# Attention rows: in ten of 32 steps the mask of unpicked edges is formed and both masks are multiplied side by side

## The chip, the cores and the metric

One core of a Trainium2 chip runs the whole program. The metric is device time in microseconds (us) of one execution, the median of three: 2342.22 us for the kernel before (2338.67 to 2346.37). The granted clock of TensorE (PE) is given as a share of its full speed.

## The reference

A network over 4096 nodes of 128 features with a sparse 4096x4096 adjacency `adj`: a filtered graph convolution, a mixture of experts, a graph attention layer, and a second mixture of experts. The change is about the attention layer:

```python
node_feats = (x @ W.T + b).reshape(num_nodes, num_heads, half)      # 8 heads of 16
attn_logits = leaky_relu(logit_parent[:, None, :] + logit_child[None, :, :], 0.2)
attn_logits = where(abs(adj)[..., None] != 0.0, attn_logits, 0.0)   # no edge: logit 0, not minus infinity
attn_probs = softmax(attn_logits, axis=1)
out = einsum('ijh,jhc->ihc', attn_probs, node_feats)
```

The exponential of a leaky ReLU of a sum of two numbers is one of two products, one factor of the row and one of the column; which of them holds depends on whether the sum is above zero. So the kernel sums, for each row i and head, a vector v_j over the edges on one side of that threshold (the picked edges) and a vector z_j over those on the other (edges, but not picked). A column without an edge has weight 1, so the plain features of those columns are summed too (the holes).

## The kernel before, in words

The layer has a stage "nodes" (L1054 to L1240), which makes the factors, and a stage "rows" (L1276 to L1648), which does the sums. In "nodes", `attn_vz` gets for each column tile of 128 nodes and each pair of heads the weights of the later matmuls: v of the even head, z of the even head, z of the odd head, v of the odd head, 51 columns each (`PART`: 17 columns in three bfloat16 parts), 204 in all. GpSimd (POOL) does one reduction there (L1174).

"rows" goes over 4 chunks of 1024 rows (`ROWS`), in each over 4 pairs of heads (`PAIRS`; g is the pair in the chunk, n the pair in all, 0 to 15), and in each pair over 32 steps (`TILES`; j), one per column tile. Masks are one byte per edge, read as fp8: the edges (2.0 or 0, from the first stage, L379) lie in `rows_edges`, 1024 rows wide. A step does:

- ScalarE (ACT), L1507: the raw mask "above the threshold" of one head, 128x1024, into one of six buffers of `rows_picked` (`RING`). By `act_heads` (L1264) it does both heads in one step of four, and otherwise the even head. VectorE (DVE) compares for the other head (L1548), one step ahead.
- DVE, L1616: picked = raw AND edges, for both heads at once, 128x512 words.
- PE, L1453: four matmuls of 102 columns by 512 rows (two heads, two halves of the rows), which add v and z over the picked edges into the four banks of `rows_sel_ps`.
- PE, L1429: two matmuls of 102 columns, which add z of both heads over all edges into `rows_pair_ps`. They are made for the tile two steps ahead (`LEAD`); step 0 makes those of three tiles. z over the unpicked edges is later had as the difference.
- PE, L1442: in 16 tiles of a pair (two in step 0, then one in each even step up to 28) three matmuls over the holes; DVE makes the masks of holes four tiles at a time (L1539, an XOR with a constant).

The order of each engine's queue is written out by hand. PE takes in step j: the pair matmuls of tile j+2, hole matmuls, a wait for `picked_ready`, the four matmuls. ACT and DVE may write buffer j once PE has done step j-6 (`step_mm`).

At the end of a pair ACT waits for the last pair matmul (in step 29) and copies `rows_pair_ps` (L1483), then makes the masks of steps 0 and 1 of the next pair. In step 1 of the next pair DVE multiplies the four banks of `rows_sel_ps` by row factors into `rows_sums` (L1560, `take_sums`), and PE's first four matmuls of the new pair wait for that, each for its bank. ACT makes two row factors after it (L1474). Once per two pairs of heads (g == 2, and g == 0 of the next chunk) PE does twelve fp32 matmuls that gather heads into `rows_mix_ps` (L1410, in steps 5 to 10 and 13 to 18, `GATHER`); ACT and DVE copy each half's result out in the steps of `TAKE` (L1262: 12 and 20; L1497, L1566). DVE finishes the rows of the chunk before in steps 21 to 30 of g == 0 and 3 to 12 of g == 1, ten parts each (`finish`, L1569), one per step. SyncE (SP) loads edges and factors, released by `step_mm`, `picked_ready` and others.

For comparison the first stage has matmuls whose output is 32 partitions wide: L307 issues four, for partitions 0, 32, 64 and 96 of one bank, after four of full width (L302); and the layer norm's L142 has outputs 8 partitions wide, between full-width ones (L137). An fp32 matmul of the program is two instructions on PE there.

## Time and profile before

| | |
|---|---|
| median of three executions | 2342.22 us (2338.67 to 2346.37) |
| the profiled execution | 2340.91 us |
| its span, first to last instruction | 2339.1 us |
| mean granted clock of PE in it | 0.886 |
| stage "rows", first to last L1453 | 916.2 to 1868.1 us |
| busy in the span | PE 77%, DVE 60%, ACT 54%, POOL 15% |

Busy time of PE counts each matmul from its start to its modelled end, and these overlap; so a stream of matmuls is read by the distance of their starts. "Idle" is the time of an engine just before an instruction, and what ended it stands behind the arrow.

### The profile page before, as it was taken

The numbers are of one execution on the slowest core, as the hardware profiler recorded it, in microseconds if no ns is written. First come the engines' busy times: TensorE is split into PE (matmuls) and PEld (weight loads), VectorE is DVE, ScalarE is ACT, GpSimd is POOL, SyncE is SP. The second block draws the span as 40 slices with busy tenths as digits, with TensorE's granted clock in tenths as the row PEclk, the third lists the DMA queues.
The fourth block names the chain that finished last, engine by engine and source line by source line (L and its number), as shares of the span: only waits on it lengthen the run. The fifth ranks groups of instructions, "written<-read, shape, count | busy, mean of one in ns | idle before, by whom it ended". The sixth has DMA issues, their size and how long they took to land. (4 is left out here: it accounts for less than half of the span.)

```text
span 2339.1 us, 22136 instructions
## 1 busy us (share of the span) xinstructions
PE 1812.0 (77%) x7213; PEld 1011.0 (43%) x7213; DVE 1412.7 (60%) x2061; ACT 1267.1 (54%) x1527; POOL 344.3 (15%) x340
## 2 busy tenths in 40 slices
PE   7899977628884644999999999999999947028883
PEld 2433323526662222555545554555455414026652
DVE  2888872615553267767687677867786733116663
ACT  2344432626661267878777786868687703014441
POOL 0000002562442000000000000000000003543433
PEclk7999996769996766999999999999999966559996
DMA  5799954424654215101210031003000033225545
GB/s 215 234 316 312 313 190 179 172 72 134 198 188 126 80 74 183 62 19 38 89 41 23 28 99 41 23 11 116 23 26 34 1 131 152 107 60 173 184 158 149
DMA packets 136448, 279.25 MB, mean 119 GB/s; under 512 B 17113, under 2 KB 95577, under 8 KB 116761
## 3 DMA queue, kind: packets, MB, share of 16 engines
q1 hardware_dynamic: 126362, 257.36, 32.7%
q0 software_dynamic: 9984, 20.60, 2.5%
q8 instruction: 56, 0.92, 0.2%
q14 instruction: 46, 0.38, 0.0%
HBM read 209.66 MB, written 80.50 MB: 124 GB/s over the span
## 5 line engine op out<-in xcount | busy, mean ns | idle before, releaser
L1507 ACT ACTIVATE rows_picked<-rows_u,rows_big_gap 128x1024 fp8e4<-128x1024 f32 x640 | 682.8, 1137 | 45.0 <-PE rows_sel_ps L1453 29.4
L1453 PE MATMUL rows_sel_ps<-rows_picked,attn_vz 128*102 128x512 fp8e4 x2048 | 535.8, 383 | 32.1 <-DVE rows_sums L1560 20.4
L1616 DVE TENSOR_TENSOR rows_picked<-rows_picked,rows_edges 128x512 int32<-128x512 int32 x512 | 347.1, 685 | 115.2 <-ACT rows_picked L1507 99.3
L1453 PEld LDWEIGHTS rows_sel_ps<-rows_picked,attn_vz 128*102 128x102 bf16 x2048 | 256.1, 126 | 246.8 <-DVE rows_picked L1616 42.1
L1429 PE MATMUL rows_pair_ps<-rows_edges,attn_vz 128*102 128x512 fp8e4 x1024 | 303.2, 383 | 53.8 <-DMA rows_edges<-edge_bytes 53.8
L1548 DVE TENSOR_SCALAR rows_picked<-rows_u,attn_gap 128x1024 fp8e4<-128x1024 f32 x384 | 285.4, 743 | 44.9 <-PE rows_sel_ps L1453 42.6
L302 PE MATMUL graph_feat_ps<-graph_sim,graph_g 128*128 128x512 f32 x512 | 236.9, 606 | 11.1 <-ACT graph_sim L334 11.1
L616 POOL IOTA route_rank_i<- 128x256 int32 x2 | 0.9, 444 | 1524.6 <-issue 1132.6
L946 POOL DMA_INDIRECT sums<-ffn_y_rows,ffn_taken x184 | 177.1, 962 | 268.4 <-DVE ffn_y_rows L985 225.4
L1429 PEld LDWEIGHTS rows_pair_ps<-rows_edges,attn_vz 128*102 128x102 bf16 x1024 | 131.2, 128 | 177.4 <-issue 103.7
L1442 PE MATMUL rows_hole_ps<-rows_holes,attn_feats 128*128 128x512 fp8e4 x768 | 205.1, 379 | 0.0
L334 ACT ACTIVATE graph_sim<-graph_sim 128x2048 f32<-128x2048 f32 x64 | 122.3, 1911 | 150.1 <-DVE graph_sim L376 150.1
L961 DVE TENSOR_TENSOR ffn_hid_low<-ffn_hid,ffn_hid_high 128x512 fp32r<-128x512 f32 (+1 forms) x193 | 130.3, 689 | 99.4 <-ACT ffn_hid_high L910 97.3
L376 DVE SCALAR_TENSOR_TENSOR graph_sim<-graph_adj 128x2048 f32<-128x2048 f32 x64 | 146.7, 2292 | 35.7 <-PE graph_feat_ps L302 34.4
L856 PE MATMUL ffn_up_ps<-ffn_x_high,ffn_wts 128*128 128x512 f32 (+1 forms) x460 | 161.3, 408 | 4.2 <-DVE ffn_hid L998 3.1
L302 PEld LDWEIGHTS graph_feat_ps<-graph_sim,graph_g 128*128 128x128 f32 x512 | 92.6, 191 | 123.8 <-issue 122.9
L829 PE MATMUL ffn_xt_ps<-ffn_ident,ffn_taken 128*128 128x128 f32 x184 | 29.1, 282 | 138.5 <-DMA ffn_taken<-ffn_slots 137.0
L910 ACT CAST ffn_hid_high<-ffn_hid 128x512 fp32r<-128x512 f32 (+1 forms) x193 | 116.0, 620 | 5.7 <-DVE ffn_hid L998 5.6
L906 ACT CAST ffn_x_high<-ffn_xt_ps 128x512 fp32r<-128x512 f32 x46 | 26.9, 585 | 169.3 <-PE ffn_xt_ps L829 169.3
L926 ACT ACTIVATE ffn_hid<-ffn_up_ps,ffn_bias 128x512 f32<-128x512 f32 x124 | 84.0, 692 | 54.9 <-PE ffn_up_ps L856 54.5
L955 DVE TENSOR_TENSOR ffn_x_low<-ffn_xt_ps,ffn_x_high 128x512 fp32r<-128x512 f32 x46 | 31.3, 680 | 134.6 <-ACT ffn_x_high L906 134.6
L1442 PEld LDWEIGHTS rows_hole_ps<-rows_holes,attn_feats 128*128 128x128 bf16 x768 | 75.2, 98 | 84.7 <-issue 1.6
(201 smaller groups left out, 2200.6 us busy)
## 6 DMA issues: line engine op xcount, KB each, us to landing
graph_adj<-adj SPq DMA_DIRECT2D x64, 1024.0 KB, 7.8
ffn_wts<-ffn_pack SPq DMA_DIRECT2D x23, 1066.0 KB, 5.3
ffn_wts<-ffn_pack SPq DMA_DIRECT2D x23, 1024.0 KB, 4.9
edge_bytes<-graph_edges SPq DMA_DIRECT2D x64, 256.0 KB, 7.9
rows_edges<-edge_bytes SPq DMA_DIRECT2D x64, 256.0 KB, 3.3
rows_u<-u_rows SPq DMA_DIRECT2D x16, 1024.0 KB, 4.6
ffn_slots<-spare_rows SPq DMA_DIRECT2D x2, 5980.0 KB, 24.2
ffn_taken<-ffn_slots SPq DMA_DIRECT2D x46, 260.0 KB, 5.6
```

Of the source, the lines that this page charges most:

```text
L302: last = nc.tensor.matmul(feat_ps[:, cc, :], g[:, j, :], sim[:, k % 2, u, :], start=j == 0, stop=j == TILES - 1)
L334: nc.scalar.activation(sim[:, k % 2, :, :], sim[:, k % 2, :, :], ACT.Tanh).then_inc(sim_ready, 1)
L376: nc.vector.scalar_tensor_tensor(out=sim[:, k % 2, :, :], in0=adj[:, k % RING, :, :], scalar=0.0, in1=adj[:, k % RING, :, :], op0=ALU.max, ...
L856: last = nc.tensor.matmul(up_ps[0:widths[b], n % UP_RING, i, :], weight(q, w)[:, at:at + widths[b]], x_part[m][:, q % 2, :], start=k == 0, ...
L946: nc.gpsimd.indirect_dma_start(sums, bass.IndirectOffsetOnAxis(taken[:, r % ROWS_RING, k, P:P + 1], 0), y_rows[:, r % Y_RING, k, :], None) ...
L961: nc.vector.tensor_tensor(hid_part[1][at], hid[at], hid_part[0][at], ALU.subtract).then_inc(low_ready, 1)
L1429: last = nc.tensor.matmul(pair_ps[0:2 * PART, hf, :], vz[:, tile, g, PART:3 * PART], mask(edges[:, tile, hf * (WORDS // 2):(hf + 1) * (WOR ...
L1442: last = nc.tensor.matmul(hole_ps[:, :], feats[:, tile, part, :], mask(holes[:, unit % 2, tile % QUAD, :]), start=tile == 0 and part == 0, ...
L1453: last = nc.tensor.matmul(sel_ps[0:2 * PART, i, hf, :], vz[:, j, g, i * 2 * PART:(i + 1) * 2 * PART], mask(picked[:, (n * TILES + j) % RIN ...
L1507: last = nc.scalar.activation(mask(picked[:, (n * TILES + j) % RING, i, :]), u[:, g % 2, i, :], ACT.Relu, bias=big_gap[:, j, h:h + 1], sca ...
L1548: nc.vector.tensor_scalar(mask(picked[:, (n * TILES + j) % RING, i, :]), u[:, g % 2, i, :], gap[:, j, h:h + 1], 2.0, ALU.is_lt, ALU.mult, ...
L1616: nc.vector.tensor_tensor(picked[:, (n * TILES + j) % RING, :, :], picked[:, (n * TILES + j) % RING, :, :], edges[:, j:j + 1, :].broadcast ...
```

## The change

The weights are laid out anew: v of the even head at 0, z of the even head at 64, z of the odd head at 115, v of the odd head at 179 of 230 columns, with 13 columns of zeros after the first and third part, which POOL writes at the start of "nodes". The ordinary four matmuls of a step are 115 columns wide in place of 102. In the ten steps j = 2, 5, ..., 29 (`split`):

- the two all-edges matmuls of that tile are left out;
- DVE makes, after the picked mask, a mask of the edges not picked, picked XOR edges (both heads at once), into one of two buffers `others`;
- each of the four matmuls becomes two of 51 columns, one writing partitions 0 to 50, the other 64 to 114 of the same bank: the v part with the picked mask, the z part with the mask of the others.

Edges are now -2.0 in place of 2.0, so that the z part has the same sign in both kinds of step, and constants follow. ACT makes both heads' masks in every third step (11 of 32) in place of every fourth (8). The copies of the gathered halves move from steps 12 and 20 to 16 and 24. Three [128,128] buffers move into the scope of "nodes".

```diff
-                    nc.vector.tensor_scalar(counts[0:1, cs], count_ps[0:1, cc, :], -0.5, float(N),
+                    nc.vector.tensor_scalar(counts[0:1, cs], count_ps[0:1, cc, :], 0.5, float(N),
...
-                        nc.vector.tensor_scalar(edges[:, k % RING, :, :].bitcast(FP8), adj[:, k % RING, :, :], 0.0, 2.0,
+                        nc.vector.tensor_scalar(edges[:, k % RING, :, :].bitcast(FP8), adj[:, k % RING, :, :], 0.0, -2.0,
...
-    PAIR = 4 * PART
+    HALF = P // 2
+    SUMS = HALF + PART
+    PAIR = 2 * SUMS
...
-            KINDS = ((w_v, 0, 0), (w_z, 0, PART), (w_z, 1, 2 * PART), (w_v, 1, 3 * PART))
+            KINDS = ((w_v, 0, 0), (w_z, 0, HALF), (w_z, 1, SUMS), (w_v, 1, SUMS + HALF))
...
+                    for at in (PART, SUMS + PART):
+                        nc.gpsimd.memset(vz[:, :, :, at:at + HALF - PART], 0.0).then_inc(gaps_zero, 1)
                     pool.wait_ge(step, 2)
...
-        ONES = 0x40404040
+        ABSENT = 0xC0C0C0C0 - (1 << 32)
+        SPLIT = TILES // 3
+        SPLIT_RING = 2
...
-        TAKE = {12: 0, 20: 1}
+        TAKE = {16: 0, 24: 1}
...
-            return (0,) if j % 4 else (0, 1)
+            return (0,) if j % 3 else (0, 1)
...
+        def split(j):
+
+            return j % 3 == 2
...
-                        rhs = sums[0:2 * PART, k, half, :] if k < 4 else zsums[0:2 * PART, k - 4, half, :]
-                        last = nc.tensor.matmul(mix_ps[:, :], gw[0:2 * PART, side, k, :], rhs,
+                        rhs = sums[0:SUMS, k, half, :] if k < 4 else zsums[0:2 * PART, k - 4, half, :]
+                        rows = SUMS if k < 4 else 2 * PART
+                        last = nc.tensor.matmul(mix_ps[:, :], gw[0:rows, side, k, :], rhs,
...
-                                    for hf in range(2):
+                                    for hf in () if split(tile) else range(2):
                                         last = nc.tensor.matmul(
-                                            pair_ps[0:2 * PART, hf, :], vz[:, tile, g, PART:3 * PART],
+                                            pair_ps[0:2 * PART, hf, :], vz[:, tile, g, HALF:HALF + 2 * PART],
...
                                 pe.wait_ge(picked_ready, n * TILES + (j + 1))
+                                if split(j):
+                                    pe.wait_ge(others_ready, n * SPLIT + j // 3 + 1)
...
-                                        last = nc.tensor.matmul(
-                                            sel_ps[0:2 * PART, i, hf, :],
-                                            vz[:, j, g, i * 2 * PART:(i + 1) * 2 * PART],
-                                            mask(picked[:, (n * TILES + j) % RING, i, hf * (WORDS // 2):(hf + 1) * (WORDS // 2)]),
-                                            start=first, stop=final_)
+                                        cols = slice(hf * (WORDS // 2), (hf + 1) * (WORDS // 2))
+                                        chosen = picked[:, (n * TILES + j) % RING, i, cols]
+                                        if split(j):
+                                            for part in range(2):
+                                                last = nc.tensor.matmul(
+                                                    sel_ps[part * HALF:part * HALF + PART, i, hf, :],
+                                                    vz[:, j, g, i * SUMS + part * HALF:i * SUMS + part * HALF + PART],
+                                                    mask(others_of(n, j)[:, i, cols] if part != i else chosen),
+                                                    start=False, stop=False)
+                                        else:
+                                            last = nc.tensor.matmul(sel_ps[0:SUMS, i, hf, :], vz[:, j, g, i * SUMS:(i + 1) * SUMS], mask(chosen),
+                                                                    start=first, stop=final_)
...
-                                sums[0:2 * PART, g % 2 * 2 + i // 2, i % 2, :], sel_ps[0:2 * PART, i // 2, i % 2, :],
-                                rho[0:2 * PART, i % 2, :], ALU.mult).then_inc(sums_ready, 1)
+                                sums[0:SUMS, g % 2 * 2 + i // 2, i % 2, :], sel_ps[0:SUMS, i // 2, i % 2, :],
+                                rho[0:SUMS, i % 2, :], ALU.mult).then_inc(sums_ready, 1)
...
+                                if split(j):
+                                    dve.wait_ge(picked_ready, n * TILES + (j + 1))
+                                    nc.vector.tensor_tensor(
+                                        others_of(n, j), picked[:, (n * TILES + j) % RING, :, :],
+                                        edges[:, j:j + 1, :].broadcast_to([P, 2, WORDS]),
+                                        ALU.bitwise_xor).then_inc(others_ready, 1)
```

## Rows read from the trace of the kernel before

**Rows 1.** The page: span, and busy time of the engines.
```profile
span 2339.1 us, 22136 instructions
PE 1812.0 (77%) x7213; PEld 1011.0 (43%) x7213; DVE 1412.7 (60%) x2061; ACT 1267.1 (54%) x1527; POOL 344.3 (15%) x340
```

**Rows 2.** Windows: the whole stage, then pairs n = 3, 4, 5; PE, loads, DVE, ACT, POOL, clock, DMA.
```profile
916.00:1870.00 954.00, 921.60 (x3996) 491.50 (x3996) 697.70 (x1094) 741.62 (x740) 0.00 (x0) 0.99 0.15 48
1089.50:1143.80 54.30, 52.59 (x240) 28.84 (x240) 40.62 (x65) 46.48 (x47) 0.00 (x0) 1.00 0.33 97
1143.80:1212.10 68.30, 65.38 (x264) 33.54 (x265) 49.36 (x77) 46.95 (x48) 0.00 (x0) 0.98 0.14 50
1212.10:1267.70 55.60, 53.16 (x242) 28.44 (x240) 47.23 (x75) 46.49 (x47) 0.00 (x0) 1.00 0.07 25
```

**Rows 3.** Timeline of PE in steady state: start, length, line, count.
```profile
1250.42 1.03 PE L1453 MATMUL rows_sel_ps<-rows_picked,attn_vz 128*102 128x512 fp8e4 x4
1251.28 0.59 PE L1429 MATMUL rows_pair_ps<-rows_edges,attn_vz 128*102 128x512 fp8e4 x2
```

**Rows 4.** What PE waited for in the stage: total us, times, longest.
```profile
PE rows_sel_ps L1453 <- DVE rows_sums L1560: 20.4, 42, 1.0
PE rows_sel_ps L1453 <- DVE rows_picked L1616: 9.9, 19, 1.4
```

**Rows 5.** Timeline of all engines where pair n = 6 goes over into n = 7.
```profile
1325.61 0.59 PE L1429 MATMUL rows_pair_ps<-rows_edges,attn_vz 128*102 128x512 fp8e4 x2
1326.24 1.01 ACT L1483 COPY rows_zsums<-rows_pair_ps 102x1024 f32<-102x1024 f32 x1 [1.29 <-PE rows_pair_ps L1429]
1331.36 1.29 DVE L1560 TENSOR_TENSOR rows_sums<-rows_sel_ps,rows_rho 102x512 f32<-102x512 f32 x2
1332.19 0.92 PE L1453 MATMUL rows_sel_ps<-rows_picked,attn_vz 128*102 128x512 fp8e4 x2 [0.81 <-DVE rows_sums L1560]
1333.32 5.29 ACT L1507 ACTIVATE rows_picked<-rows_u,rows_big_gap 128x1024 fp8e4<-128x1024 f32 x5
1333.58 0.42 PE L1453 MATMUL rows_sel_ps<-rows_picked,attn_vz 128*102 128x512 fp8e4 x1 [0.46 <-DVE rows_sums L1560]
```

**Rows 6.** Timelines of PE and its loads: 32-wide outputs between full-width matmuls.
```profile
153.42 1.45 PE L302 MATMUL graph_feat_ps<-graph_sim,graph_g 128*128 128x512 f32 x3
154.80 0.40 PE L307 MATMUL graph_count_ps<-graph_edges,graph_ones 128*32 128x512 fp8e4 x4
155.13 0.30 PEld L302 LDWEIGHTS graph_feat_ps<-graph_sim,graph_g 128*128 128x128 f32 x2 [0.23 <-issue]
```

**Rows 7.** Timelines of PE and its loads: 8-wide outputs one after another (norm0).
```profile
20.26 2.74 PE L142 MATMUL norm_var_ps<-norm_square,norm_into_row 128*8 128x512 f32 x6
20.69 0.09 PEld L142 LDWEIGHTS norm_var_ps<-norm_square,norm_into_row 128*8 128x8 f32 x1 [0.34 <-issue]
```

**Rows 8.** Timeline of DVE and PE in pair n = 4, from the second copy on.
```profile
1187.31 0.69 DVE L1566 COPY rows_total<-rows_mix_ps 64x512 f32<-64x512 f32 x1 [6.23 <-PE rows_mix_ps L1410]
1192.71 0.68 DVE L1616 TENSOR_TENSOR rows_picked<-rows_picked,rows_edges 128x512 int32<-128x512 int32 x1
1193.31 0.68 DVE L1584 SCALAR_TENSOR_TENSOR rows_rest<-rows_rest,rows_scale 128x512 f32<-128x512 f32 x1
1193.91 0.74 DVE L1548 TENSOR_SCALAR rows_picked<-rows_u,attn_gap 128x1024 fp8e4<-128x1024 f32 x1
1194.58 0.68 DVE L1616 TENSOR_TENSOR rows_picked<-rows_picked,rows_edges 128x512 int32<-128x512 int32 x1
1205.55 1.07 PE L1453 MATMUL rows_sel_ps<-rows_picked,attn_vz 128*102 128x512 fp8e4 x4 [0.87 <-DVE rows_picked L1616]
```

**Rows 9.** Timeline of DVE: an operation that waits for the one before it.
```profile
23.04 0.68 DVE L174 TENSOR_SCALAR norm_rstd<-norm_var_ps 8x512 f32<-8x512 f32 x1 [1.99 <-PE norm_var_ps L142]
23.75 3.34 DVE L176 RECIPROCAL norm_rstd<-norm_rstd 8x512 f32<-8x512 f32 x1
```

**Rows 10.** The group on POOL in that stretch: busy us, mean ns, idle before.
```profile
L1174 POOL PARTITION_ALL_REDUCE attn_cmax<-nodes_top x1 | 0.4, 397 | 103.3 <-DVE nodes_top L1204 103.3
```

More of the change, by code:

```diff
@@ L1047, in attention @@
         cmax_col = s.sbuf("cmax_col", [P, 1])
-        wt, parent_block = s.sbuf("wt", [P, P]), s.sbuf("parent_block", [P, P])
         bcol, acol, pcol = s.sbuf("bcol", [P, 1]), s.sbuf("acol", [P, 1]), s.sbuf("pcol", [P, 1])
         heads8 = s.sbuf("heads8", [P, HEADS])
-        blocks = s.sbuf("blocks", [P, P])
         with Scope(nc, "nodes") as t:
@@ L1058, in attention @@
             ident = t.sbuf("ident", [P, P])
+            wt, parent_block, blocks = (t.sbuf(n, [P, P]) for n in ("wt", "parent_block", "blocks"))
             child8 = t.sbuf("child8", [P, HEADS])
@@ L1076, in attention @@
             feat_cast, feat_rest = t.sem("feat_cast"), t.sem("feat_rest")
-            cast = t.sem("cast")
+            cast, gaps_zero = t.sem("cast"), t.sem("gaps_zero")
             left = t.sem("left")
@@ L1261, in attention @@
         GATHER = {**{5 + k: (0, k) for k in range(6)}, **{13 + k: (1, k) for k in range(6)}}
-        TAKE = {12: 0, 20: 1}
+        TAKE = {16: 0, 24: 1}
         def act_heads(j):
-            return (0,) if j % 4 else (0, 1)
+            return (0,) if j % 3 else (0, 1)
         def compared(j):
-            return j - j // 4
+            return j - j // 3
+        def split(j):
+            return j % 3 == 2
         def finished(m, part):
@@ L1281, in attention @@
             picked = t.sbuf("picked", [P, RING, 2, WORDS], I32)
+            others = t.sbuf("others", [P, SPLIT_RING, 2, WORDS], I32)
             holes = t.sbuf("holes", [P, 2, QUAD, WORDS // 2], I32)
@@ L1299, in attention @@
             absent_in = [t.sem(f"absent_in{i}") for i in range(2)]
-            raw_ready, cmp_ready, picked_ready, step_mm = map(
-                t.sem, ("raw_ready", "cmp_ready", "picked_ready", "step_mm"))
+            raw_ready, cmp_ready, picked_ready, others_ready, step_mm = map(
+                t.sem, ("raw_ready", "cmp_ready", "picked_ready", "others_ready", "step_mm"))
             holes_ready, holes_used, hole_taken = map(t.sem, ("holes_ready", "holes_used", "hole_taken"))
@@ L1316, in each_chunk, with others_of @@
                 after(ROWS)
+            def others_of(n, j):
+                return others[:, (n * SPLIT + j // 3) % SPLIT_RING, :, :]
             def mask(words):
@@ L1540, in make_holes @@
                             holes[:, unit % 2, :, :], edges[:, tile:tile + QUAD, hf * (WORDS // 2):(hf + 1) * (WORDS // 2)],
-                            ONES, None, ALU.bitwise_xor).then_inc(holes_ready, 1)
+                            ABSENT, None, ALU.bitwise_xor).then_inc(holes_ready, 1)
                     def compare(n, g, j):
@@ L1614, in run @@
                                 dve.wait_ge(raw_ready, n * TILES + (j + 1))
-                                dve.wait_ge(cmp_ready, n * compared(TILES) + compared(j))
+                                dve.wait_ge(cmp_ready, n * compared(TILES - 1) + compared(j))
                                 nc.vector.tensor_tensor(
@@ L1712 @@
                     gather_w[r, side, h, to] = -1.0 if h % 2 else 1.0
-                    gather_w[PART + r, side, h, to] = 1.0 if h % 2 else -1.0
-                    gather_w[h % 2 * PART + r, side, 4 + h // 2, to] = 1.0
+                    gather_w[P // 2 + r, side, h, to] = 1.0 if h % 2 else -1.0
+                    gather_w[h % 2 * PART + r, side, 4 + h // 2, to] = -1.0
     scales = np.zeros((P, 2), np.float32)
     scales[0:PART, 0] = -0.8
-    scales[PART:2 * PART, 1] = -0.8
+    scales[P // 2:P // 2 + PART, 1] = -0.8
     def pad_rows(w, rows):
```

## The prediction

> **What bounds the kernel now.** The page first [rows 1]: PE is busy 77% of the span, far ahead of the others, but that is a mean over stages. So next the windows of the "rows" stage, 954 us of the 2339 [rows 2]: PE is busy 922 us of it, ACT 742, DVE 698, at a granted clock of 0.99, which is the upper level (2.4 GHz). Busy PE proves little, as matmuls overlap, so I read the distance of starts: four matmuls of 1.03 us in all, and the next group 0.86 us after the first began, 0.216 us each, and no idle time between [rows 3]; one alone lasts 0.379 us. Pair n = 3 has 240 matmuls, 240 x 0.216 = 51.8 us of its 54.3 us [rows 2]. What PE waits for in the whole stage is 30 us [rows 4], two thirds of it at the changes of pair. So the stage is bound by the number of PE's slots, and a slot saved is worth 0.216 us, unless it lies in front of a wait that ends at the same moment all the same. The other two engines are not far below: in pair 3 ACT is busy 46.5 of 54.3 us and DVE 40.6 [rows 2].
>
> **Slots removed.** Ten tiles of 32 lose two matmuls each, 20 per pair, 320 in the 16 pairs. Those of tile 2 stand in step 0, ahead of the wait for the sums. That wait is set elsewhere: the last pair matmul starts at 1325.83 and lets ACT copy at 1326.24; two steps' masks follow, DVE's sums begin at 1331.36, and PE, idle 0.81 us by then, gets its first bank at 1332.19 [rows 5]. With two matmuls fewer it waits 0.43 us longer. So 18 per pair count: 16 x 18 x 0.216 = **-62.2 us**.
>
> **The eight half-width matmuls.** Do two of them share a slot, and what does it cost to enter and leave that form? The stage does not show it, the first stage does, with four outputs of 32 partitions: four matmuls together last 0.40 us, as long as one alone [rows 6]. So outputs on different partitions do run at the same time, and I take four slots for eight halves, as many as before. The next pair's weights must load while this one streams. Rows 7 show that for one column group: six matmuls for the same 8 partitions within 2.74 us, 0.43 us apart, with the load at 20.69 hidden. The second half starts some ns after the first, and its load is then not fully hidden; an exposed load of 102 columns makes a matmul 0.42 in place of 0.379 us [rows 5], so one of 51 columns costs about 0.02 us, once per step, not per pair of halves: 144 x 0.02 = **+2.9 us** (between 0 and 0.04 each).
>
> **Entering and leaving.** The three full matmuls end at 153.42 + 1.45 = 154.87, and the narrow ones start at 154.80; these end at 155.20, and the next full load starts at 155.13 [rows 6]. Both times the start is 0.07 us before the end of the one before, where in the stream it is 0.379 - 0.216 = 0.163 us before. So each change of form costs 0.093 us, and its first load is exposed: 0.02 us for 51 columns, 0.045 for 115 (0.04 for 102). In all 0.113 + 0.138 = 0.25 us a split step. The tenth, step 29, lies behind the last pair matmul and before the wait for the sums, covered by the 0.43 us of above; if that cover goes it is 4 us more. So 144 x 0.25 = **+36.0 us**. The ends for this price are 0 (halves and full width overlap as any two) and 0.39 (each change waits for the full 0.163, with the same loads). I take the middle, measured on just such a change, though beside fp32 matmuls.
>
> The Trainium skill, "TensorEngine Tiling (Array Packing)", Key Properties, says that a change of tiling mode drains TensorE; by a complete drain the sum would be some 20 us higher, while rows 6 show the start before the end.
>
> **DVE.** It issues the next operation 0.60 us after an AND starts and 0.67 after a compare [rows 8]. The XOR needs the AND before it complete; such a pair starts 0.71 apart instead of 0.60 [rows 9]. So each XOR adds 0.60 + 0.11 = 0.71, ten a pair 7.1 us, less three compares (2.0): 40.6 + 5.1 = 45.7 us. The queue behind the XOR holds the next compare, which PE needs a step later. **ACT** gets three masks more, 1.04 us each (five in 5.29, the last 1.14) [rows 5]: 46.5 + 3.1 = 49.6 us. PE's pair becomes 54.3 - 3.9 + 2.3 + 0.2 = 52.9 us. Both stay below it, ACT at 94%. From 1333.3, where ACT resumes, it has 39 masks to do, 40.6 us, and one row factor, before PE's holes of step 28, which come 188 slots, nine changes of form and 1.1 us later, 44 us. The cover is thin but there, and the six buffers carry it. Taken as 0.
>
> **The finishing parts.** Ten DVE parts in two pairs of each later chunk, some 7 us per ten (DVE is busy 6.6 us longer in pair 5 than in pair 3 [rows 2]). In n = 4 DVE first waits 6.2 us for the copy in step 20, which throws away its lead, and then PE waits for masks, 0.87 us at once [rows 8]. Pair 4 is 14.0 us longer than pair 3 [rows 2]; its 24 gathering instructions at 0.43 us [rows 7] are 10.3 of that, so some 3.7 us are such waits. With the copy at step 24 there is no such wait; but DVE needs some 20.8 us for ten steps with parts (7.0, ten ANDs, seven compares, three XORs, the copy), PE 14.6 (64 slots, three changes of form), and a lead of five steps is worth 7 to 8: little remains, -3 a chunk. In g == 1 the parts follow the sums with no lead: before 1.3 us lost (pair 5 against pair 3) [rows 2], now three or four XORs more against a PE that is faster, +3. Three chunks: about **0**, between -9 and +12.
>
> **Nothing for:** 115 in place of 102 columns (loads hidden); DVE operations on 115 partitions (not longer, their free size is the same); two memsets on POOL at the start of "nodes", where POOL is idle 103 us before its reduction [rows 10]; two more semaphores to clear. SP's loads wait for the same steps. Their price is bounded by 0 and 1 us together.
>
> **Sum.** -62.2 + 36.0 + 2.9 = -23.3. Against the profiled execution's own 2340.9 us (1.3 below the median) that gives 2317.6, so **2318 us**, likely 2306 to 2332.
>
> **Rivals.** (1) *Slower: the loads of the halves are exposed.* If a load into a half of the array can't be made while that half streams, each of the three later pairs of halves pays what the first pays, 0.113: 144 x 3 x 0.113 = +49, so 2367 us. It decides from 0.16 us per split step upwards, the net gain of a step (23.3/144). For it: no row has two column groups alternating. Against: rows 7, where the load goes in behind a running matmul of the same columns. The Trainium skill, "TensorE: Matmul & The Clock Gate", Part 3 (row/col tiling), has it that a load overlaps running matmuls only where the row group differs, and these halves share all rows; rows 7 and rows 3 speak against that. Chance 0.10. (2) *The placement does not act:* 51-wide outputs are done one after another, four slots more, 144 x 4 x 0.216 = +124, so 2442. Against it rows 6. Chance 0.04. (3) *No change:* either a change of form costs the full wait (+20), or ACT at 94% and DVE lose their lead and the saved 1.4 us per pair come back as waits for masks (+23): 2338 to 2342. For it: the thin cover. Chance 0.13. (4) *Cheaper changes:* the measured ones stand beside fp32; at half the price -41, so 2300. Chance 0.08. The forecast keeps 0.65.
>
> **How the numbers follow.** A measurement of this kernel tells some 0.3% from no change, 7 us. Faster: 0.65 + 0.08, with a little of each at the edge, 0.74. Same 0.11. Slower 0.15, with the upper end of (3). The range: from 2297 (under case 4) to 2350 (over case 3), leaving out (1), (2) and the far ends.
>
> **What would show it.** L1429's matmuls fall from 1024 to 704. In the split steps eight L1453-like matmuls come in four pairs, some ns apart in a pair, 0.22 us from pair to pair; 0.43 in place of 0.22 is (2), 0.33 is (1). The first pair begins 0.07 us before the end of the matmul ahead; so does the load after it. Pair n = 3 lasts 52.9 us. ACT's copy no longer waits 6 to 8 us for the gather. PE's waits for `rows_picked` stay near 10 us; at 30 or more it is (3). The stage's granted clock stays at 0.99; a fall would make the forecast wrong by a cause that I don't price.

## The result and the profile after

The changed kernel takes 2332.73 us (median of ten executions, 2325.51 to 2339.49) against 2342.8 (2337.7 to 2347.66): ratio 0.9953, 95% interval 0.9936 to 0.997. That is 10 us faster where 24 were forecast: within the stated range, but less than half the size. The profiled execution took 2335.98 us. Every ratio compares executions in the chip's fast state; the one slow execution of all runs (2985.67 us, in experiment 11) is left out.

The windows of the stage and of pairs 3, 4, 5 and 11; columns as in [rows 2]:

```profile
916.00:1862.00 946.00, 907.99 (x4328) 429.35 (x4328) 777.25 (x1207) 796.87 (x788) 0.00 (x0) 0.98 0.15 51
1090.30:1144.50 54.20, 52.46 (x262) 25.12 (x261) 45.68 (x71) 49.12 (x50) 0.00 (x0) 0.97 0.29 88
1144.50:1207.70 63.20, 61.30 (x285) 28.94 (x284) 54.23 (x83) 50.99 (x51) 0.00 (x0) 1.00 0.17 59
1207.70:1265.10 57.40, 51.99 (x261) 24.17 (x260) 52.03 (x81) 49.40 (x50) 0.00 (x0) 1.00 0.08 28
1569.50:1622.00 52.50, 50.76 (x262) 24.49 (x261) 45.34 (x71) 48.57 (x50) 0.00 (x0) 1.00 0.30 91
```

Pairs 3 and 11 do the same work. Pair 11 lasts 52.5 us, near the 52.9 of the prediction; pair 3 lasts 54.2, as long as before, and its clock column says 0.97. DVE is busy 45.7 us, as worked out, and ACT 49.1 where 49.6 were. Pair 4 is 5.1 us shorter than before, pair 5 is 1.8 longer.

A split step, on PE:

```profile
1252.53 0.59 PE L1444 MATMUL rows_pair_ps<-rows_edges,attn_vz 128*102 128x512 fp8e4 x2
1253.06 0.40 PE L1474 MATMUL rows_sel_ps<-rows_picked,attn_vz 128*51 128x512 fp8e4 x1
1253.06 0.40 PE L1474 MATMUL rows_sel_ps<-rows_others,attn_vz 128*51 128x512 fp8e4 x1
1253.29 0.38 PE L1474 MATMUL rows_sel_ps<-rows_picked,attn_vz 128*51 128x512 fp8e4 x1
...
1253.73 0.38 PE L1474 MATMUL rows_sel_ps<-rows_picked,attn_vz 128*51 128x512 fp8e4 x1
1254.04 0.82 PE L1457 MATMUL rows_hole_ps<-rows_holes,attn_feats 128*128 128x512 fp8e4 x3
```

The first two halves start together and last 0.40 us, the next pair follows 0.23 us later, the last starts at 1253.73: four slots for eight halves. The first half starts 0.07 us before the end of the matmul ahead (1252.53 + 0.59 = 1253.12), and the full-width one at 1254.04 0.07 us before the end of the last half (1254.11). All of this is [rows 6] over again.

The same place as [rows 5], where pair 6 goes over into pair 7:

```profile
1329.86 1.03 PE L1444 MATMUL rows_pair_ps<-rows_edges,attn_vz 128*102 128x512 fp8e4 x4
1330.72 1.46 PE L1457 MATMUL rows_hole_ps<-rows_holes,attn_feats 128*128 128x512 fp8e4 x6
1333.17 0.93 PE L1480 MATMUL rows_sel_ps<-rows_picked,attn_vz 128*115 128x512 fp8e4 x2 [0.98 <-DVE rows_sums L1584]
1334.56 0.42 PE L1480 MATMUL rows_sel_ps<-rows_picked,attn_vz 128*115 128x512 fp8e4 x1 [0.46 <-DVE rows_sums L1584]
1335.17 0.68 PE L1480 MATMUL rows_sel_ps<-rows_picked,attn_vz 128*115 128x512 fp8e4 x1 [0.19 <-DVE rows_sums L1584]
1335.64 1.06 PE L1444 MATMUL rows_pair_ps<-rows_edges,attn_vz 128*102 128x512 fp8e4 x2
1336.49 1.91 PE L1480 MATMUL rows_sel_ps<-rows_picked,attn_vz 128*115 128x512 fp8e4 x4
```

PE now idles 0.98 us ahead of the first bank where it was 0.81. That is 0.17 us more and not 0.43, since the changes of form in step 29 (0.26 us) fall into the same wait: from the last all-edges matmul to the first matmul behind the sums it takes 6.37 us here in both kernels. And behind the sums every matmul is slow: four from 1336.49 take 1.91 us in place of 1.03, 0.43 us from start to start. The windows around it show why, in the last column but two:

```profile
1333.00:1335.00 2.00, 1.25 (x3) 0.38 (x3) 1.81 (x4) 1.94 (x3) 0.00 (x0) 1.00 0.00 0
1335.10:1338.50 3.40, 3.33 (x8) 1.78 (x9) 3.02 (x7) 3.40 (x5) 0.00 (x0) 0.50 0.84 308
1338.50:1342.00 3.50, 3.50 (x20) 1.53 (x19) 3.46 (x6) 3.50 (x5) 0.00 (x0) 1.00 0.00 0
```

The granted clock is 0.50, TensorE's lower level (1.2 GHz), for 3.4 us, in which PE issues 8 matmuls in place of some 16: 1.7 us lost. Such a drop stands behind the sums of nine of the fifteen changes of pair; in the kernel before behind four. One of the four, from the trace of before, at the start of pair 4:

```profile
1145.60:1149.00 3.40, 3.21 (x9) 1.63 (x9) 3.05 (x6) 3.40 (x4) 0.00 (x0) 0.50 0.86 316
```

At three of the fifteen changes, into pairs 5, 9 and 13, the kernel before has no pause ahead of the first bank: PE comes late, after waits for masks while DVE makes the finishing parts, and goes on without idle time. The changed kernel has 0.86 us there. The change into pair 5, before and after:

```profile
1210.82 1.46 PE L1442 MATMUL rows_hole_ps<-rows_holes,attn_feats 128*128 128x512 fp8e4 x6
1212.12 0.66 PE L1453 MATMUL rows_sel_ps<-rows_picked,attn_vz 128*102 128x512 fp8e4 x2
```

```profile
1210.92 0.93 PE L1480 MATMUL rows_sel_ps<-rows_picked,attn_vz 128*115 128x512 fp8e4 x2 [0.86 <-DVE rows_sums L1584]
```

In the stage's first pair the upper level comes 9.3 us after the first matmul, before it came after 2.7.

**Where the time went**, from the distances of starts in both traces (stage from first to last of its matmuls up to `rows_sel_ps`: 957.8 us before, 945.6 after):

| | before | after | difference |
|---|---|---|---|
| slots left out, 320 x 0.216 | | | -69.1 |
| lost in step 0 of the 16 pairs (waits for the sums; 3.9 of the difference in the three changes that had no pause) | 34.8 | 41.2 | +6.4 |
| changes of form, 160 split steps x 0.256 | 0 | 41.0 | +41.0 |
| waits for masks in the pairs with g == 0, finishing | 9.6 | 0.2 | -9.4 |
| the same, g == 1 | 4.5 | 13.4 | +8.9 |
| lower clock in steps 1 and 2, four and nine drops (step 2's changes of form are counted above) | 5.8 | 14.1 | +8.3 |
| lower clock at the start of the stage's first pair | 1.4 | 3.6 | +2.2 |
| sum | | | -11.7 (measured -12.2) |

The profiled execution's span is only 4.9 us shorter since its stage began 5.5 us later, at 916.2 us in place of 910.7. In the profiled executions of all fourteen kernels below it began between 912.6 and 917.5, of those that leave the kernel before almost as it is too, so that is the one early execution of before and no effect of the change.

### The profile page after: what moved, and what is told of

Read it like the earlier page. It is cut to its first block and busy times, and to the rows that moved or that the text cites. A ratio compares the mean times of both kernels' runs of the same rounds, so it can differ in the third digit from the quotient of the medians.

```text
span 2334.2 us, 23108 instructions
## 1 busy us (share of the span) xinstructions
PE 1800.3 (77%) x7533; PEld 950.6 (41%) x7533; DVE 1493.1 (64%) x2173; ACT 1319.9 (57%) x1575; POOL 347.6 (15%) x342
## 5 line engine op out<-in xcount | busy, mean ns | idle before, releaser
L1531 ACT ACTIVATE rows_picked<-rows_u,rows_big_gap 128x1024 fp8e4<-128x1024 f32 x688 | 736.5, 1137 | 88.5 <-PE rows_sel_ps L1480 39.2
L1480 PE MATMUL rows_sel_ps<-rows_picked,attn_vz 128*115 128x512 fp8e4 x1408 | 383.5, 392 | 33.2 <-DVE rows_sums L1584 24.9
L1572 DVE TENSOR_SCALAR rows_picked<-rows_u,attn_gap 128x1024 fp8e4<-128x1024 f32 x336 | 250.6, 746 | 72.9 <-PE rows_sel_ps L1480 44.4
L1480 PEld LDWEIGHTS rows_sel_ps<-rows_picked,attn_vz 128*115 128x115 bf16 x1408 | 181.6, 135 | 207.1 <-DVE rows_picked L1640 53.5
L1444 PE MATMUL rows_pair_ps<-rows_edges,attn_vz 128*102 128x512 fp8e4 x704 | 214.5, 391 | 53.9 <-DMA rows_edges<-edge_bytes 53.9
L1474 PE MATMUL rows_sel_ps<-rows_picked,attn_vz 128*51 128x512 fp8e4 x640 | 168.0, 384 | 4.4 <-DVE rows_others L1646 4.2
L1474 PE MATMUL rows_sel_ps<-rows_others,attn_vz 128*51 128x512 fp8e4 x640 | 166.7, 384 | 0.0
L1444 PEld LDWEIGHTS rows_pair_ps<-rows_edges,attn_vz 128*102 128x102 bf16 x704 | 91.0, 129 | 138.8 <-issue 91.0
```

The lines of the kernel that those rows point to most:

```text
L1444: last = nc.tensor.matmul(pair_ps[0:2 * PART, hf, :], vz[:, tile, g, HALF:HALF + 2 * PART], mask(edges[:, tile, hf * (WORDS // 2):(hf + 1) ...
L1474: last = nc.tensor.matmul(sel_ps[part * HALF:part * HALF + PART, i, hf, :], vz[:, j, g, i * SUMS + part * HALF:i * SUMS + part * HALF + PART],
L1480: last = nc.tensor.matmul(sel_ps[0:SUMS, i, hf, :], vz[:, j, g, i * SUMS:(i + 1) * SUMS], mask(chosen), start=first, stop=final_)
L1531: last = nc.scalar.activation(mask(picked[:, (n * TILES + j) % RING, i, :]), u[:, g % 2, i, :], ACT.Relu, bias=big_gap[:, j, h:h + 1], sca ...
L1572: nc.vector.tensor_scalar(mask(picked[:, (n * TILES + j) % RING, i, :]), u[:, g % 2, i, :], gap[:, j, h:h + 1], 2.0, ALU.is_lt, ALU.mult, ...
```

## The experiments

**Theory 1**: the two removed matmuls of step 0 lengthened a pause that was already there, and this longer pause brings the drops of the clock. **Theory 2**: the drops are chance or come from the half-width form. Every ratio is against the kernel before on the same chip. A "drop" is one counted in the profiled execution in the pairs.

### 1. The pause filled with unused matmuls (e1_fill2)

```diff
+                                if first:
+                                    for _ in range(2):
+                                        nc.tensor.matmul(mix_ps[:, :], feats[:, 0, 0, :],
+                                                         mask(edges[:, 0, 0:WORDS // 2]), start=True, stop=True)
                                 pe.wait_ge(picked_ready, n * TILES + (j + 1))
```

> The changed kernel with two more full-width matmuls in step 0 of each pair, ahead of the wait for the masks, into a bank that is free then (their result is used by nothing): they fill the 0.43 us that the removed all-edges matmuls of tile 2 left. Theory 1 (the longer pause ahead of the sums drops TensorE's clock to its lower level in the first steps of most pairs, nine pairs against four before, 1.7 us each): the drops fall back to four or so and the time falls by 5 to 9 us against the changed kernel although PE does more, ratio to before some 0.992. Theory 2 (the drops are chance or come from the half-width form; what is missing of the gain went into waits for masks): the same number of drops and the same time as the changed kernel, ratio 0.9955, within 3 us.

Measured: 2322.96 us, ratio 0.9908 (0.9894 to 0.9923), two drops. More work on PE, 10 us less time than the changed kernel. The timeline of pair 7:

```profile
1326.64 0.59 PE L1465 MATMUL rows_mix_ps<-rows_edges,attn_feats 128*128 128x512 fp8e4 x2
1327.79 0.93 PE L1484 MATMUL rows_sel_ps<-rows_picked,attn_vz 128*115 128x512 fp8e4 x2 [0.56 <-DVE rows_sums L1588]
...
1330.49 1.03 PE L1484 MATMUL rows_sel_ps<-rows_picked,attn_vz 128*115 128x512 fp8e4 x4
```

The idle time is 0.56 us, less than the 0.81 of the kernel before, and the four matmuls of step 1 take 1.03 us again.

### 2. Tile 2 kept whole (e2_keep_tile2)

```diff
-            return j % 3 == 2
+            return j % 3 == 2 and j > 2
```

> The changed kernel with nine split steps in place of ten: tile 2 keeps its two all-edges matmuls (they stand in step 0, ahead of the wait for the sums), its four full-width matmuls, and needs no XOR. Theory 1: two fewer changes of form and one XOR less per pair, and a pause as short as before, so fewer drops of the clock: 0.2 x 16 = 3 us from the changes of form plus 5 to 9 us from the clock, ratio to before some 0.990. Theory 2: 3 us alone, ratio 0.994. If the removed matmuls of tile 2 were worth their slots after all, this is 16 x 0.43 = 7 us slower than the changed kernel less the 3: ratio 0.997.

Measured: 2316.56 us, 0.9885 (0.987 to 0.99), one drop. Sixteen split steps fewer, and 16 us faster than the changed kernel, most of it eight drops of 1.7 us: the tenth split step of each pair was a loss.

### 3. All-edges matmuls four tiles ahead (e3_lead4)

```diff
-        LEAD = 2
+        LEAD = 4
```

> The changed kernel with the all-edges matmuls four tiles ahead of the step in place of two: step 0 of a pair does those of tiles 0, 1, 3 and 4, and the last one stands in step 27. That fills the pause ahead of the sums with work that is needed, and lets ACT copy the all-edges sums two steps earlier. Theory 1: the pause nearly closes (eight matmuls in place of four ahead of the wait), no drops of the clock in the pairs, and PE gains 0.4 to 1 us a pair besides: 12 to 25 us faster than the changed kernel, ratio to before 0.985 to 0.990. Theory 2 (clock by chance): only the 0.4 to 1 us a pair, 7 to 16 us, with drops as many as in the changed kernel.

Measured: 2303.62 us, 0.9839 (0.9823 to 0.9854), one drop. The pairs with odd g have no wait for the sums left, those with even g 2.2 us; the first pair of all lost some 4 us more in its step 0 than in the changed kernel (8.2 against 4.1), its edges for tile 4 being late.

### 4. Finishing parts later in the pair (e4_finish_late)

```diff
-                                if tail and g == 1 and 3 <= j < 13:
-                                    finish(c, 1, j - 3)
+                                if tail and g == 1 and 16 <= j < 26:
+                                    finish(c, 1, j - 16)
```

> The changed kernel with the ten finishing parts of the second half in steps 16 to 25 of pair g == 1, in place of 3 to 12. Pairs 5, 9 and 13 of the changed kernel have some 5 us more of waits for masks in steps 3 to 13 than the same pairs before had beyond their share. If VectorE's lack of lead there is the cause, these pairs fall from 57.4 us to about 54 each, since the lead built up by step 16 covers the parts: 8 to 12 us faster than the changed kernel, ratio to before 0.991. If those waits come from the XOR work alone, wherever the parts stand, the waits move along and the time is the same, 0.9955.

Measured: 2326.21 us, 0.992 (0.9903 to 0.9936), eleven drops. Pair 5 of it:

```profile
1208.50:1263.20 54.70, 51.52 (x262) 24.33 (x261) 52.33 (x81) 48.82 (x50) 0.00 (x0) 1.00 0.09 30
```

54.7 us in place of 57.4, so 3 x 2.7 = 8 us, as expected of the lead of DVE; the median moved by 6.5.

### 5. The longer pause alone, in the kernel before (b1_pause)

```diff
-                                for tile in range(LEAD + 1) if first else (j + LEAD,):
+                                for tile in range(LEAD) if first else (2, 3) if j == 1 else (j + LEAD,):
```

> The kernel before, with nothing of the change, but the all-edges matmuls of tile 2 moved from step 0 to step 1, so that PE reaches the wait for the sums 0.43 us earlier, as in the changed kernel. The number of matmuls is the same. By slots alone: 16 x 0.43 = 7 us slower than before (two slots are moved from under the wait to behind it), with four drops of the clock as before. Theory 1 (a longer pause brings the drops): nine to twelve drops in the pairs, 1.7 us each, so 15 to 20 us slower in all, ratio to before 1.007 to 1.009. Theory 2 (the half-width form, or chance, brings them): 7 us, ratio 1.003.

Measured: 2347.72 us, 1.002 (1.0009 to 1.003), **no drop at all**. By its intervals the time is what the slots cost or less. PE's pause at the place of [rows 5] is 1.24 us here, longer than the changed kernel's 0.98. In this form theory 1 fell: a longer pause alone did not bring drops here.

### 6. The pause filled in the kernel before (b2_fill2)

The edit of experiment 1, in the kernel before.

> The kernel before with two more matmuls in step 0 of each pair (their result is used by nothing), which shorten its pause by 0.43 us. By slots alone the same time, as they lie under the wait. Theory 1: the four drops of the clock fall to none or one, 5 to 7 us faster than before, ratio 0.997 to 0.998. Theory 2: ratio 1.000.

Measured: 2337.86 us, 0.9986 (0.9977 to 0.9995), no drop. So some of the pause's cost was there before the change, 3 us (5 to 7 were expected).

### 7. The half-width form alone (d1_halves_only)

```diff
-                                    for hf in () if split(tile) else range(2):
+                                    for hf in range(2):
...
-                                                    mask(others_of(n, j)[:, i, cols] if part != i else chosen),
+                                                    mask(chosen),
```

and no XOR and no wait for it.

> The changed kernel with the half-width matmuls of the ten steps alone: both halves take the picked mask, no mask of the others is made (no XOR), and the all-edges matmuls stay in all 32 steps, so PE does as many slots as before plus the changes of form. From the trace of the changed kernel a split step costs 0.24 us, 160 of them 39 us; the later copies give back some 9 us. So 28 to 32 us slower than before, ratio 1.012 to 1.014. The pause ahead of the sums is as long as before, so by theory 1 there are four drops of the clock or fewer; if the half-width form itself brought them there would be nine or more and the time 10 us above that.

Measured: 2372.78 us, 1.0136 (1.012 to 1.0151), three drops. The half-width form alone does not bring more drops than the kernel before has; but its pause is not the old one, since step 29's changes of form shorten it to 0.43 to 0.72 us from 0.69 to 0.98. It costs what its starts say.

### 8. A version meant to beat both (c2_lead4_finish_keep2)

Experiments 2, 3 and 4 together, and in the first pair the four-tile lead only from step 1 on.

> A version meant to beat both: the changed kernel with the all-edges matmuls four tiles ahead (in the first pair of all only from step 1 on, since the edges of tile 4 have not come yet), the finishing parts of the second half in steps 16 to 25, and nine split steps, tile 2 kept whole. Against the run with four tiles ahead alone: 3 x 2.8 = 8 us from the finishing parts, 16 x 0.25 = 4 us from the changes of form, some 5 us from the start of the first pair, less what tile 2's two matmuls cost where no pause hides them (up to 8 x 0.43 = 3.5 us): some 13 us, so 2290 us, ratio to before 0.978. If ScalarE, at 49 us of work for a pair of 50 us, becomes the bound, the pairs stay at 50 us and only the parts and the start are gained, ratio 0.980.

Measured: 2289.03 us, 0.9779 (0.9766 to 0.9793), no drop: 52.0 us under the kernel before on its chip (2340.99); on the chip of experiment 12 that kernel took 2342.88. Its pairs 3 and 5:

```profile
1079.10:1129.30 50.20, 50.20 (x260) 25.07 (x259) 43.37 (x68) 46.79 (x48) 0.00 (x0) 1.00 0.31 95
1192.20:1245.80 53.60, 51.25 (x260) 24.90 (x259) 51.44 (x80) 47.25 (x48) 0.00 (x0) 1.00 0.09 30
```

In pair 3 PE is busy all of the 50.2 us.

### 9. The same two matmuls behind the pause (a1_fill_behind)

The edit of experiment 1, with `if j == 1` in place of `if first`.

> The changed kernel with the same two unused matmuls per pair as in the run that filled the pause, but in step 1, behind the wait for the sums. If it is the place that counts (theory 1: they help because they fill the pause), the drops of the clock stay near the changed kernel's (six or more) and the two slots are paid: 16 x 0.43 = 7 us slower than the changed kernel, ratio to before 1.000 to 0.996. If any more work on PE keeps the clock up (theory 2), it is as fast as the run with the pause filled, 0.991.

Measured: 2335.33 us, 0.9973 (0.9959 to 0.9987), nine drops. It is the place that counts, not the amount of work. The two slots cost less than expected: the median is 2.6 us above the changed kernel's, not 7.

### 10. The pause filled whole (a2_fill6)

Six in place of two.

> The changed kernel with six unused matmuls in step 0 of each pair: 1.3 us, about the whole pause ahead of the first bank of the sums (last matmul to first matmul behind the sums 1.36 us, of which 0.22 are the last one's slot). Theory 1: no drop of the clock at all, so the time is the changed kernel's less all its drops, and no faster than with two fillers by more than their remaining drops (two, 3.4 us): ratio 0.989 to 0.991. If a part of the six slots is not hidden it costs up to 16 x 0.2 = 3 us. Theory 2: 0.9955.

Measured: 2316.46 us, 0.9884 (0.9869 to 0.9899), no drop: 26 us under the kernel before on that chip, and 6.5 under experiment 1 by the medians, more than its two drops. Its pair 7:

```profile
1323.77 1.46 PE L1465 MATMUL rows_mix_ps<-rows_edges,attn_feats 128*128 128x512 fp8e4 x6
1325.06 0.78 PE L1484 MATMUL rows_sel_ps<-rows_picked,attn_vz 128*115 128x512 fp8e4 x2
```

### 11. The rest of the change alone (d2_xor_only)

From the changed kernel: all-edges matmuls in all steps, four full-width matmuls, the XOR made and waited for.

> The changed kernel with the rest of the change but not its half-width matmuls: the XOR is made and PE waits for it in the ten steps, ACT makes both heads in every third step, but the four matmuls stay full width on the picked mask and the all-edges matmuls stay in all steps. PE has as many slots as before. VectorE's and ScalarE's added work should be hidden under 54 us pairs apart from the finishing parts in g == 1 (some 3 us in each of three pairs), and the copies at 16 and 24 give back 9 us: 3 to 6 us faster than before, ratio 0.997 to 0.999. If the added work costs on its own, 1.000 or above. With the run of the halves alone and the removed slots (-62) this must add up to the changed kernel.

Measured: 2342.27 us, 0.9997 (0.9988 to 1.0006), two drops. Less than the expected gain, since g == 1 costs more:

```profile
1210.10:1268.40 58.30, 53.83 (x241) 29.01 (x240) 52.02 (x81) 49.69 (x50) 0.00 (x0) 1.00 0.07 28
```

Pair 5 lasts 58.3 us against 55.6 [rows 2]; the XOR is not free where the finishing parts stand.

### 12. What helped, without the change (c3_before_lead4)

Kernel before with the four-tile lead, copies in steps 16 and 24, finishing parts in 16 to 25.

> The kernel before with what helped beside the change: all-edges matmuls four tiles ahead (not in the first pair's step 0), copies in steps 16 and 24, finishing parts of the second half in steps 16 to 25; no half-width matmuls, no XOR, 102 columns. It tells what the half-width form is worth once the pause is closed. A pair without gathering then has 240 slots, 51.9 us, against 50.2 us for the combined version: 16 x 1.7 = 27 us slower than that, 2316 us, ratio to before 0.989. If the split steps were worth only what the first measurement gave (10 us), it would be 2299, 0.982.

Measured: 2306.32 us, 0.9843 (0.983 to 0.9857), no drop. The half-width form, with the XOR and ACT's third masks that it needs, is worth 17 us on top of this by the times of experiment 8 and 15 by the two ratios (on two chips), not 27. Its pairs 3 and 5:

```profile
1088.30:1140.20 51.90, 51.90 (x242) 28.91 (x241) 39.10 (x62) 44.42 (x44) 0.00 (x0) 1.00 0.31 92
1204.30:1256.20 51.90, 51.90 (x241) 28.87 (x240) 46.68 (x73) 44.28 (x44) 0.00 (x0) 1.00 0.09 31
```

From here to experiment 8 pair 3 gains 1.7 us (51.9 to 50.2), but pair 5 loses 1.7 (51.9 to 53.6): three such pairs, 3.4 us short of the gain each, account for the 10 us between 27 and 17.

### 13 and 14. Another pace, with and without the longer pause (b3_pause_pace, b4_pace)

Both: the kernel before and four unused matmuls in step 27. b3 has the edit of experiment 5 besides.

```diff
                                 pe.wait_ge(picked_ready, n * TILES + (j + 1))
+                                if j == 27:
+                                    for _ in range(4):
+                                        nc.tensor.matmul(mix_ps[:, :], feats[:, 0, 0, :],
+                                                         mask(picked[:, (n * TILES + j) % RING, 0, 0:WORDS // 2]),
+                                                         start=True, stop=True)
```

> The kernel before with the longer pause of b1_pause (all-edges matmuls of tile 2 in step 1) and four unused matmuls in step 27 of each pair, well away from the pause, so that the pairs come at another pace: 0.86 us longer each, 14 us in all. If a longer pause brings drops wherever its place in time allows it (and b1_pause was spared by its pace), there are more drops here than in the run with the other pace alone, four to six against two or three, and the difference of the two times is over the 7 us of slots, some 10 us: 2366 us. If the half-width form is needed, both have the same few drops and differ by 7 us or less.

> The control: the kernel before with its own pause and the same four unused matmuls in step 27. By slots 16 x 4 x 0.216 = 14 us slower than before, 2357 us, with two to four drops of the clock; in pairs where VectorE's and ScalarE's work stood in PE's way some of the 14 us are hidden (the finishing pairs), so 10 to 14.

Measured: 2366.64 us, 1.0106 (1.0088 to 1.0123), six drops, against 2354.98 us, 1.005 (1.0036 to 1.0064), two drops. Two of the six, then the two, as windows:

```profile
976.10:979.50 3.40, 3.40 (x10) 1.69 (x9) 2.79 (x6) 3.40 (x4) 0.00 (x0) 0.50 0.70 287
1099.00:1102.40 3.40, 3.40 (x9) 1.67 (x8) 2.79 (x6) 3.40 (x5) 0.00 (x0) 0.50 0.81 308
```

```profile
1341.00:1344.40 3.40, 3.40 (x10) 1.49 (x9) 2.79 (x6) 3.40 (x4) 0.00 (x0) 0.51 0.61 251
1641.40:1644.80 3.40, 3.40 (x10) 1.56 (x9) 2.74 (x6) 3.40 (x4) 0.00 (x0) 0.50 0.92 346
```

The difference is 11.7 us, of which 32 matmuls moved behind the ones that covered the pause are 6.9 (32 x 0.216); the other 4.8 are some three drops of 1.7 us, where the two profiles differ by four. No half-width matmul is in either, so that form is not needed for six drops. That the longer pause brings them does not follow, as the next rows show.

**What follows from all of them.** Experiments 1, 2, 6 and 10 show that a pause filled wholly or in part takes most drops away, and experiment 9 that it is the filling that does it. What goes with their number is seen when the pauses of all sixteen traces are laid beside the times at which the granted clock changed. Within one trace these times lie on one even beat that does not follow the pairs: in the changed kernel two neighbouring drops start 54.61 us apart at two places and 64.85 to 64.86 at four, while the ends of their pauses are 54.2 and 64.6 to 64.8 us apart. The table counts pauses by where they ended: 1.7 to 2.6 us ahead of a moment of that beat ("in place"), or not.

| idle ahead of the first bank | in place | with a drop | elsewhere | with a drop |
|---|---|---|---|---|
| 0.69 to 0.98 us (before, experiments 11 and 14) | 9 | 8 | 30 | 0 |
| 0.86 to 1.15 us (changed kernel, 4 and 9) | 28 | 28 | 17 | 1 |
| 1.12 to 1.41 us (5 and 13) | 6 | 6 | 18 | 0 |
| 0.23 to 0.72 us (1, 2, 3, 6, 7, 8 and 12) | 23 | 6 | 52 | 1 |

A pause of the old length that ended in place brought a drop in 8 of 9 cases, a longer one in all 34. The kernel before has four pauses in place and four drops, the changed kernel nine and nine, experiment 5 none and none, experiment 13 six and six. One of the changed kernel's nine stands in a pause that the kernel before does not have (into pair 9). So the lengthening by 0.17 us is not shown to bring any drop, and theory 1 does not hold as it was put: what counts is that there is a pause, not cut to the lengths of the last row, and where its end falls. In theory 2 the half-width form is out by experiments 7 and 13, and chance in the sense that nothing in the trace tells the drops apart is out by the table. What remains of chance is the place: it follows from the lengths of the pairs, and no experiment moved the pauses alone, so the table is read from traces and not a test. The kernel's change itself altered those lengths; that nine of its pauses fell in place was not aimed at, and the prediction could not have known it. The bounds 1.7 and 2.6 were read from the same traces, so they are not tested on another.

## Why the prediction was right and wrong

- *Bound by PE's slots:* right. Where PE has neither pause nor drop (pair 3 of experiments 8 and 12) it is busy without a gap.
- *The granted clock stays at 0.99:* **this is the step that failed.** The prediction named it as a condition and put its cost at nothing ("by a cause that I don't price"), and the step on the removed slots priced the pause ahead of the sums by its length alone. The runs showed that behind such a pause PE can run at the lower clock for 3.4 us, 1.7 us lost: five more drops (+8.3) and the later rise in the first pair (+2.2) are +10.5 us of the profiled pair of executions. With the pause filled, experiment 10 is 26 us under the kernel before, where the forecast had 24. Four drops stood in the trace of before, hidden in the mean of 0.99, and one of them in a row that the prediction used: pair 4, granted clock 0.98 [rows 2]. The 3.7 us that it put down to waits for masks there contain that drop's 1.7.
- *Slots removed, -62.2:* in slots right. Of the 320, 32 lie ahead of the wait: -69.1 + 6.9 = -62.2. The cover for step 29 held too: from the last all-edges matmul to the first one behind the sums it takes 6.25 to 6.54 us in both kernels at twelve changes of pair, and the pause is 0.17 us longer, 0.43 less 0.26. What it left out is the three changes without a pause before, where the same stretch took 7.8 us and now takes 6.25: 1.3 us more lost in each, 3.4 in all beyond the 0.17. Moving the copy freed PE of its waits for masks in g == 0, and part of what that gave is idle time ahead of the sums.
- *The eight halves and the changes of form, +38.9 together:* 41.0 in the trace for 160 steps, so 36.9 for the 144 that count: 0.256 us each where 0.27 was forecast. The trace agrees with the choice of 0.093 us per change from a row beside fp32 matmuls. The Trainium skill, "TensorEngine Tiling (Array Packing)", Key Properties, has it that a change of tiling mode drains TensorE; in this trace the narrow matmul starts 0.07 us before the end of the one ahead, where in the stream it is 0.163, so a drain but for 0.07 us.
- *Rival 1, loads exposed:* out. The loads below are those of the third pair of halves, whose matmuls start at 1253.51; they run while the second pair does (from 1253.29 for 0.38 us), and the pairs of halves are 0.22 us apart. The Trainium skill, "TensorE: Matmul & The Clock Gate", Part 3, lets loads overlap only matmuls of another row group; here they do on the same rows:

```profile
1253.29 0.10 PEld L1474 LDWEIGHTS rows_sel_ps<-rows_others,attn_vz 128*51 128x51 bf16 x1
1253.30 0.10 PEld L1474 LDWEIGHTS rows_sel_ps<-rows_picked,attn_vz 128*51 128x51 bf16 x1
```

- *Rival 2, no side by side:* out, by the split step shown. *Rival 4, cheaper changes:* out, 0.256 us a step against 0.27.
- *ACT at 94%, DVE at 46 us:* 49.1 and 45.7 us, and the cover held outside the finishing pairs. Rival 3's second half (masks late everywhere) did not happen.
- *Finishing, 0 between -9 and +12:* -9.4 + 8.9 = -0.5. The two halves of it, -3 and +3 a chunk, were right each; experiments 4 and 11 show the second. Of the first, the 3.4 us of the new pauses were lost again ahead of the sums.
- *The sum*, -23.3 against -11.7 by the table: of the 11.6 between them the clock is 10.5 and step 0 is 3.6 beyond the forecast (the three new pauses), while the changes of form give back 2.0 and the finishing parts 0.5. The clock's price is in part the luck of where the pauses fell: the ten executions of the changed kernel lie over 14 us and their mean granted clock between 0.875 and 0.882, while experiments 2 and 10, with nearly the same work, lie over 3 and 6 us at 0.884 to 0.888.

## What to carry to other kernels

Work that stands ahead of a wait is not always free to remove, and work taken out elsewhere can open a pause where there was none: look whether the granted clock falls behind the wait, in windows of a few us, since a stage's mean of 0.99 hides four drops. A pause that can't be closed is better filled with work that is needed anyway (here matmuls of later tiles, 29 us over the change), and only the split steps outside of it pay. Before a gain is credited to a change, try its side measures without it: here some 37 of the best version's 52 to 54 us (2342.9 - 2306.3, on another chip) come from the lead, the copies and the finishing parts, and 17 (2306.3 - 2289.0) from the half-width form. And before a count of drops is put down to the length of a pause, look at where the pauses stand in time.

## What the runs showed of the hardware that was not expected

Two unused matmuls per pair made the kernel 10 us faster in one place and not in the place after it. A drop of the granted clock to 0.50 lasted 3.4 us wherever it was seen in the pairs, and began 4.9 to 6.4 us after the pair's first matmul. In the stage's first pair the upper level came 9.0 to 9.4 us after the first matmul in the kernels with two matmuls fewer in step 0 (the changed kernel, experiments 4, 5, 9 and 13), 12.6 in experiment 3, where that pair waits for its edges, and 2.7 to 5.8 in the others. At the same place in time a pause of 0.69 to 0.98 us brought a drop 8 times in 9 and one of 0.86 to 1.41 us 34 times in 34; elsewhere they brought one in 65. So one profile of one kernel tells little about the next one's count, as each change of pace moves the pauses.
